# A four-part network on one core: smaller GpSimd share in the scanned layers, double-buffered norms, merged class-expert matmuls, weights fetched ahead

**Profile.** One profiled execution on the slowest core, in us unless ns is written; L12 is line 12 of the kernel. 1 busy time (PEld: TensorE's weight loads), 2 busy tenths in 40 slices (PEclk: granted clock), 3 DMA queues, 4 the chain that ended last, 5 costly groups with the idle time before them and its releaser, 6 DMA issues. The chain is left out here.

```text
span 19733.0 us, 188314 instructions
## 1 busy us (share of the span) xinstructions
PE 17533.9 (89%) x54582; PEld 9889.0 (50%) x54582; DVE 17496.0 (89%) x12183; ACT 12743.8 (65%) x25437; POOL 17596.1 (89%) x9862
## 2 busy tenths in 40 slices
PE   6679999999998998989999999999998989999979
PEld 3355545455554554545545455554554545555446
DVE  5649999999999999999999999999999999999932
ACT  6736666666666666666666666666666666666621
POOL 5539999999999999999999999999999999999910
PEclk7779999999999999999999999999999999999979
DMA  1113333333333333333333333333333333333310
GB/s 57 50 46 107 106 107 106 106 107 106 106 106 107 105 107 107 106 107 106 106 107 107 106 106 107 106 107 107 105 107 107 106 107 106 107 106 107 106 31 4
DMA packets 950637, 1930.80 MB, mean 98 GB/s; under 512 B 119772, under 2 KB 136296, under 8 KB 949064
## 3 DMA queue, kind: packets, MB, share of 16 engines
q1 hardware_dynamic: 949608, 1918.75, 35.0%
HBM read 1902.09 MB, written 16.22 MB: 97 GB/s over the span
## 5 line engine op out<-in xcount | busy, mean ns | idle before, releaser
L460 POOL TENSOR_TENSOR tw_W<-tw_dtu,tw_Bs 128x864 f32<-128x864 f32 x6144 | 12231.0, 2017 | 45.8 <-DVE tw_E L684 45.1
L752 PE MATMUL tw_y<-tw_G,ident 128*128 128x512 f32 (+1 forms) x24576 | 10317.6, 551 | 1404.1 <-DVE tw_G L696 802.3
L563 ACT ACTIVATE tw_E<-tw_dt,tw_A 128x288 f32<-128x288 f32 x17280 | 7756.3, 492 | 2901.4 <-DVE tw_G L696 2760.6
L684 DVE TENSOR_TENSOR_SCAN tw_E<-tw_E,tw_W 128x864 f32<-128x864 f32 x4224 | 8250.2, 1953 | 379.1 <-ACT tw_E L563 312.5
L752 PEld LDWEIGHTS tw_y<-tw_G,ident 128*128 128x128 f32 x24576 | 4574.7, 195 | 6247.4 <-issue 3539.4
L696 DVE TENSOR_TENSOR tw_G<-tw_E,tw_Cs 128x864 f32<-128x864 f32 x4224 | 4459.4, 1056 | 471.0 <-DVE tw_E L684 14.6
L469 POOL TENSOR_TENSOR tw_G<-tw_G,tw_Cs 128x864 f32<-128x864 f32 x1536 | 3095.6, 2015 | 359.5 <-DVE tw_G L682 353.8
L682 DVE TENSOR_TENSOR_SCAN tw_G<-tw_E,tw_W 128x864 f32<-128x864 f32 x1536 | 2990.4, 1947 | 48.8 <-ACT tw_E L563 48.2
L793 PE MATMUL tw_pairs<-tw_upad,tw_diag 128*128 128x288 f32 x9216 | 2475.3, 410 | 0.5 <-ACT tw_upad L606 0.5
L793 PEld LDWEIGHTS tw_pairs<-tw_upad,tw_diag 128*128 128x128 f32 x9216 | 1736.0, 189 | 666.9 <-ACT tw_upad L606 41.0
L620 ACT ACTIVATE tw_ucz<-tw_pairs,tw_vecs 128x288 f32<-128x288 f32 x1152 | 573.1, 498 | 1519.9 <-PE tw_pairs L793 1518.6
(11 more groups left out here) (236 smaller groups left out, 11199.5 us busy)
## 6 DMA issues: line engine op xcount, KB each, us to landing
tw_Bs<-tw_kept SPq DMA_DIRECT2D x3072, 288.0 KB, 4.4
tw_Cs<-tw_kept SPq DMA_DIRECT2D x3072, 288.0 KB, 3.6
fm_Bs<-fm_kept SPq DMA_DIRECT2D x64, 288.0 KB, 4.3
fm_Cs<-fm_kept SPq DMA_DIRECT2D x64, 288.0 KB, 3.6
tw_w_in<-in_t_w_in SPq DMA_DIRECT2D x24, 576.0 KB, 5.4
tw_kept<-tw_dbc SPq DMA_DIRECT2D x384, 36.0 KB, 2.6
em_x<-in_xT SPq DMA_DIRECT2D x4, 1728.0 KB, 8.2
tw_w_out<-in_t_w_out SPq DMA_DIRECT2D x24, 288.0 KB, 4.0
```

What stands on the lines that cost most here:

```text
L460: pool.tensor_tensor(W[:, n % RING, :].rearrange("p (c t) -> p c t", c=ND3), dtu[blk % 2][:, d, :].rearrange("p (c t) -> p c t", c=ND3), B ...
L563: last = act.activation(decay(n)[:, chunk(c)], dt[blk % 2][:, d, chunk(c)], ACT.Exp, scale=A[:, d, c, n % NST:n % NST + 1])
L684: dve.tensor_tensor_scan(h, h, w, 0.0, ALU.mult, ALU.add).then_inc(s["H_done"], 1)
L752: last = pe.matmul(y[:, lo:hi], B.ident[:], G[:, n % RING, lo:hi], start=False, stop=(n == STEPS - 1), skip_group_check=True)
```

**Starting point.**

| | before |
|---|---|
| time, median of 3 (lowest to highest) | 19738.95 us (19738.4 to 19740.52) |
| the profiled execution: its own time, its span | 19734.83 us, 19733.0 us |
| busy of the span | PE 17533.9 us (89%), DVE 17496.0 (89%), ACT 12743.8 (65%), POOL 17596.1 (89%) |
| mean granted TensorE clock | 0.96 |
| towers issue their first weight load at | 1235.64 us |
| first weight load of the norm behind the towers issued at | 18838.11 us |

**Computes.**

```python
h = tok(x)                                   # 64 images x 36 patches, 192 wide: 2304 tokens
h = h + mamba(layernorm(h))                  # one scan block
h = h + ffn0(layernorm(h))                   # 6 class tokens of each image through pairs of 5+5 experts, all others through one
h = h + towers(layernorm(h))                 # 24 bidirectional scan layers, then an RMS norm with weights
h = h + ffn1(layernorm(h))                   # 8 routed experts and a shared one

def _layer(carry, p):                        # of the towers
    hid, res = carry
    res = hid + res
    h = _rms(res, nw)                        # res * rsqrt(mean(res^2) + eps) * nw
    u, z = split(h @ ipw.T)
    yf = _ssm_dir(u, z, ...)                 # forward
    yb = _ssm_dir(u[:, ::-1], z[:, ::-1], ...)[:, ::-1]
    return ((yf + yb) @ opw.T, res)

def _ssm_dir(u, z, cw, cb, xw, dw, db, Al, Dv):
    uc = silu(causal_conv(u, cw, cb))
    dtr, Bm, Cm = split(uc @ xw.T)
    dt = softplus(dtr @ dw.T + db)
    # for each of 16 states n: H_n[t] = exp(-exp(Al_n) * dt[t]) * H_n[t-1] + dt[t]*uc[t]*Bm_n[t];  y += H_n * Cm_n
    return (y + uc * Dv) * silu(z)

# class token i of ffn0, PAIRS[i] = two (a, c)
eouts = [gelu(tok @ A1_W[a] + A1_b[a]) @ A2_W[c] + A2_b[c] for a, c in PAIRS[i]]
out_i = sum(eouts * gate_i)
```

**Patch.** Towers: the diagonals (`k...`) are built by ScalarE (four copies of 128x128 for each chunk and direction, six for `kD`) instead of GpSimd, in other steps of the window. Of the refinement of the inverse root, ScalarE does the square and the subtraction of 3 (`less`), GpSimd the two multiplications (`half`, and in `xn`). The steps of `POOLED` stand about three apart. Norms: all tiles have two buffers, and the mean, centring and squaring of block b+1 are issued before block b is finished; one activation table is loaded ahead. Class experts: tokens that use the same expert go through one matmul (128 or 192 columns instead of 64), and one VectorE instruction handles all users of an output expert. The weights of the class, patch and routed experts are held outside their stages and are fetched within the norm before, each with a semaphore of its own.

```diff
+        def var(blk):
+            return ps[0:KD, 1, blk % 2, :, 0:HB]
+        if weight_d is not None or fetch:
             @block.sync
             def _(sp):
-                sp.dma_start(nw[:], weight_d).then_inc(w_in, 16)
-                sp.wait_ge(w_in, 16)
+                if weight_d is not None:
+                    sp.dma_start(nw[:], weight_d).then_inc(w_in, 16)
+                for tile, source, loaded in fetch:
+                    sp.dma_start(flat(tile), source).then_inc(loaded, 16)
+                if weight_d is not None:
+                    sp.wait_ge(w_in, 16)
         @block.tensor
         def _(pe):
-            for blk in range(NBLK):
-                if centre:
-                    wait(pe, centred, ND * (done_c + blk))
-                    for hf in range(2):
-                        for k in range(ND):
-                            last = pe.matmul(ps[0:KD, 0, hf, 0:HB], B.mean_w[:],
-                                             src[:, k, blk * TB + hf * HB:blk * TB + (hf + 1) * HB],
-                                             start=(k == 0), stop=(k == ND - 1))
-                    last.then_inc(mean_done, 1)
-                pe.wait_ge(squared, done + blk + 1)
-                wait(pe, logged, 2 * (done + blk))
+            def means(blk):
+                if blk >= 2:
+                    pe.wait_ge(centred, ND * (done_c + blk - 1))
                 for hf in range(2):
                     for k in range(ND):
-                        last = pe.matmul(ps[0:KD, 1, hf, 0:HB], B.mean_w[:], sq[:, k, hf * HB:(hf + 1) * HB],
+                        last = pe.matmul(ps[0:KD, 0, blk % 2, hf, 0:HB], B.mean_w[:],
+                                         src[:, k, blk * TB + hf * HB:blk * TB + (hf + 1) * HB],
                                          start=(k == 0), stop=(k == ND - 1))
+                last.then_inc(mean_done, 1)
+            def variances(blk):
+                pe.wait_ge(squared, done + blk + 1)
+                if blk >= 2:
+                    pe.wait_ge(logged, 2 * (done + blk - 2) + 1)
+                for hf in range(2):
+                    for k in range(ND):
+                        last = pe.matmul(ps[0:KD, 1, blk % 2, hf, 0:HB], B.mean_w[:],
+                                         sq[:, blk % 2, k, hf * HB:(hf + 1) * HB], start=(k == 0), stop=(k == ND - 1))
                 last.then_inc(var_done, 1)
+            if centre:
+                means(0)
+            for blk in range(NBLK):
+                if centre and blk + 1 < NBLK:
+                    means(blk + 1)
+                variances(blk)
         @block.scalar
         def _(act):
-            for blk in range(NBLK):
+            def square(blk):
                 if centre:
                     act.wait_ge(centred, ND * (done_c + blk + 1))
-                wait(act, var_done, done + blk)
-                act.activation(sq[:], work[:, :, cols(blk)], ACT.Square).then_inc(squared, 1)
+                if blk >= 2:
+                    act.wait_ge(var_done, done + blk - 1)
+                act.activation(sq[:, blk % 2], work[:, :, cols(blk)], ACT.Square).then_inc(squared, 1)
+            act.preload_act_table_set(TABLES)
+            square(0)
+            for blk in range(NBLK):
+                if blk + 1 < NBLK:
+                    square(blk + 1)
                 act.wait_ge(var_done, done + blk + 1)
-                wait(act, scaled, done + blk)
-                act.activation(halves(veps[:]), var, ACT.Identity, bias=B.eps[0:KD, :]).then_inc(logged, 1)
+                if blk >= 2:
+                    act.wait_ge(scaled, done + blk - 1)
+                act.activation(halves(veps[:, blk % 2]), var(blk), ACT.Identity, bias=B.eps[0:KD, :]).then_inc(logged, 1)
                 act.wait_ge(logged, 2 * (done + blk) + 1)
-                act.activation(lnv[:], veps[:], ACT.Ln).then_inc(logged, 1)
+                act.activation(lnv[:, blk % 2], veps[:, blk % 2], ACT.Ln).then_inc(logged, 1)
                 act.wait_ge(logged, 2 * (done + blk) + 2)
-                act.activation(rstd[:], lnv[:], ACT.Exp, scale=-0.5).then_inc(rooted, 1)
+                act.activation(rstd[:, blk % 2], lnv[:, blk % 2], ACT.Exp, scale=-0.5).then_inc(rooted, 1)
         @block.vector
         def _(dve):
-            if weight_d is not None:
-                dve.wait_ge(w_in, 16)
-            for blk in range(NBLK):
+            def subtract(blk):
+                dve.wait_ge(mean_done, done_c + blk + 1)
+                for k in range(ND):
+                    dve.tensor_tensor(halves(dst[:, k, cols(blk)]), halves(src[:, k, cols(blk)]), mean(blk),
+                                      ALU.subtract).then_inc(centred, 1)
+            def finish(blk):
+                root = rstd[:, blk % 2]
                 if centre:
-                    dve.wait_ge(mean_done, done_c + blk + 1)
-                    for k in range(ND):
-                        dve.tensor_tensor(halves(dst[:, k, cols(blk)]), halves(src[:, k, cols(blk)]), mean,
-                                          ALU.subtract).then_inc(centred, 1)
                     dve.wait_ge(centred, ND * (done_c + blk + 1))
                 dve.wait_ge(rooted, done + blk + 1)
-                sharpen_root(dve, rstd[:], veps[:], lnv[:], refined, 3 * (done + blk))
-                both = rstd[:].unsqueeze(1).broadcast_to([KD, ND, TB])
+                sharpen_root(dve, root, veps[:, blk % 2], lnv[:, blk % 2], refined, 3 * (done + blk))
                 if weight_d is None:
+                    both = root.unsqueeze(1).broadcast_to([KD, ND, TB])
                     dve.tensor_tensor(dst[:, :, cols(blk)], work[:, :, cols(blk)], both, ALU.mult).then_inc(scaled, 1)
                 else:
...
+            if weight_d is not None:
+                dve.wait_ge(w_in, 16)
+            if centre:
+                subtract(0)
+            for blk in range(NBLK):
+                if centre and blk + 1 < NBLK:
+                    subtract(blk + 1)
+                finish(blk)
...
 PLAN = {
-    0: ["square", "scale"], 1: ["meansq", "kf0"], 2: ["o0", "xn", "kb0"], 3: ["o1", "A"],
-    4: ["u0", "kf1"], 5: ["cf0", "kb1"], 6: ["u1", "kf2"], 7: ["cb0", "kb2"], 8: ["u2"], 9: ["cf1"], 10: ["z0"],
-    11: ["cb1"], 12: ["z1"], 13: ["cf2"], 14: ["z2"], 15: ["cb2"], 17: ["silu"], 19: ["kD"],
+    0: ["square", "scale"], 1: ["meansq"], 2: ["o0", "half"], 3: ["o1", "less", "xn", "A", "kf0"],
+    4: ["u0", "kb0"], 5: ["cf0"], 6: ["u1", "kf1"], 7: ["cb0"], 8: ["u2", "kb1"], 9: ["cf1"], 10: ["z0", "kf2"],
+    11: ["cb1"], 12: ["z1", "kb2"], 13: ["cf2"], 14: ["z2"], 15: ["cb2"], 17: ["silu"],
     20: ["xf"], 21: ["xb"], 22: ["df0", "df1"], 23: ["df2", "db0"], 24: ["db1", "db2"], 25: ["plus"],
-    28: ["qf"], 29: ["qb"], 31: ["A>"],
+    28: ["qf"], 29: ["qb"], 30: ["kD"], 31: ["A>"],
 }
-POOLED = (6, 8, 10, 13, 17, 21, 23, 29)
+POOLED = (6, 9, 12, 15, 17, 20, 23, 29)
...
             def piece(name, b, lay, blk):
                 d, k = way(name), blk % 2
-                if name[0] == "k" and name != "kD":
-                    c = int(name[2])
-                    pool.wait_ge(s["w_x_in"], 64 * lay + 64)
-                    wait(pool, s["conv_full"], 6 * b)
-                    pool.tensor_tensor(diag[:, d * ND3 + c, :, :], B.ident[:].unsqueeze(1).broadcast_to([128, 4, 128]),
-                                       taps[:, d, c, 0:4].unsqueeze(2).broadcast_to([128, 4, 128]),
-                                       ALU.mult).then_inc(s["conv_diag"], 1)
-                elif name == "kD":
-                    pool.wait_ge(s["w_x_in"], 64 * lay + 64)
-                    wait(pool, s["sum_done"], STEPS * (b - 1) + NST + 1)
-                    pool.tensor_tensor(diagD[:], B.ident[:].unsqueeze(1).broadcast_to([128, 2 * ND3, 128]),
-                                       taps[:].rearrange("p d c k -> p (d c) k")[:, :, 4:5]
-                                       .broadcast_to([128, 2 * ND3, 128]), ALU.mult).then_inc(s["D_diag"], 1)
+                if name == "half":
+                    pool.wait_ge(s["root2_done"], b + 1)
+                    pool.tensor_tensor(spare[:], spare[:], veps[:], ALU.mult).then_inc(s["half_done"], 1)
                 elif name == "xn":
-                    pool.wait_ge(s["rstd_done"], b + 1)
+                    pool.wait_ge(s["less_done"], b + 1)
                     wait(pool, s["z_full"], 3 * b)
-                    pool.tensor_tensor(spare[:], rstd[:], rstd[:], ALU.mult).then_inc(s["refined"], 1)
-                    pool.wait_ge(s["refined"], 4 * b + 1)
-                    pool.tensor_tensor(spare[:], spare[:], veps[:], ALU.mult).then_inc(s["refined"], 1)
-                    pool.wait_ge(s["refined"], 4 * b + 2)
-                    pool.tensor_tensor(spare[:], spare[:], minus[0:KD, 1:2].broadcast_to([KD, TN]), ALU.add)\
-                        .then_inc(s["refined"], 1)
-                    pool.wait_ge(s["refined"], 4 * b + 3)
```

(239 more changed lines are left out.)

5 lines of the change are left out of this document (1 added, 4 removed), and 2 rows, old and new, of the table FIRST.

**Outcome.** Change in run time: -0.31%.

| | before | changed |
|---|---|---|
| median (lowest to highest) | 19738.95 us (19735.83 to 19744.76), 7 runs | 19677.67 us (19673.27 to 19681.5), 7 runs |
| ratio | | 0.9969, 95% interval 0.9959 to 0.9978 |
| the profiled execution's span | 19733.0 us | 19677.3 us |
| all stages outside the towers, by first and last instruction | 2136 us | 1913 us |
| the towers, from ScalarE's first instruction in them | 17597 us | 17764 us |

The change gains 61 us where 390 were forecast. The stages outside the towers gain 223 us; the towers, forecast 150 us shorter, are 167 us longer.

A forecast was written before the change was run, and what follows sets the result against it. VectorE was taken to set the pace in the towers, GpSimd close behind. Gains of 150 (towers), 80 (weight waits), 50 (class experts) and 110 (norms) sum to 390 us, so 19350 us, range 19190 to 19530.

The forecast's parts named there:

- 240 us outside the towers: Stages outside the towers: 80 us from hidden weight waits, 50 from the class experts and 110 from the norms.
- the five norms: Outside the towers: each takes about 61 us in a serial chain; overlapped, without repeated table loads, about 39: minus 110.
- The class experts: Outside the towers: first matmuls, 61.7 us, halved by merging; second set saves 15; minus 50 with fewer VectorE instructions.
- the hidden fetches: Three expert stages: weight waits of 39 us (routed) and an estimated 44 (the two others) all hidden, minus 80.
- the term of the towers: Towers: 150 us gained, about half of VectorE's movable waits, mainly scans waiting for ScalarE's decays, plus small gaps.
- a few stalls in a layer's last block: Towers, last block of each layer: the diagonals on ScalarE will cost a few stalls; no size given.
- GpSimd's relief mostly off the path: Towers: GpSimd loses about 470 us, mostly off the path, as VectorE hardly ever waits for W.
- The way in which the forecast feared to be wrong: Towers: ScalarE's extra 16 us a layer land on decays in full, 380 us, nothing gained there: 19880 us; slower 0.05.

**Why the prediction was wrong.**

The prediction gave 19350 us, from 240 us outside the towers and 150 inside; the kernel took 19677.67 us instead of 19738.95, a gain of 61.

The stages outside gained 223 us of the 240, so they were sized about rightly in sum. By the first and last instructions of each stage in the two traces the five norms went from 277 to 168 us, a gain of 109 where 110 were forecast. That this agrees so closely is luck: the norm with weights took 33 us before, not the 61 assumed for each, and gained only 6, while three of the others gained more than the 22 assumed. The class experts went from 145 to 62 us, of which 33 were their wait for weights and 50 the rest, mainly the merged work (the first set of matmuls went from 61.7 to 33.3 us, near the forecast half, the second from 46.6 to 17.3, twice the gain forecast). The patch expert gained 5 us and the routed experts 28, where 11 and 39 had been waits for weights: the hidden fetches gave some 66 us of the 80. Together these are 225 us; the whole stretch outside the towers shows 223.

The step that failed is the term of the towers: 150 us gained were forecast, and they lost 167. The forecast counted ScalarE's new work, diagonals and refinement of the root together, as some 16 us of busy time a layer on an engine with room, and a few stalls in a layer's last block. What the refinement costs by going back and forth between GpSimd and ScalarE stood in the sum at nothing. The moved operations were counted by their durations, and the chain that they belong to was not followed. In the changed kernel that chain is square on ScalarE, product on GpSimd, subtraction on ScalarE, two products on GpSimd, and each engine takes its part only when its turn in program order comes. In one block the subtraction, 0.52 us long, had to wait behind a decay that itself waited 1.66 us for VectorE, and GpSimd's next product, though GpSimd had fitted in another operation of 2.02 us meanwhile, waited 0.89 us for it (178 us over the towers). On average the normed input `xn` was ready 14.46 us into the block instead of 13.17, and TensorE waited 403 us for it over the towers instead of 155.

**The main cause of the measured outcome is this hand-over, and it costs in two ways, 325 us in all.** With the refinement back on GpSimd alone, and `xn` with it one step earlier, everything else as in the change, the kernel took 19352.68 us instead of 19677.67. The larger share is the clock: after waiting some 2.0 us for `xn`, TensorE fell to half clock in 118 of 192 blocks (in the block looked at, a mean of 0.62 granted over the next 4.5 us; the same four matmuls took 2.81 us instead of 1.61). With three useless matmuls in each block's wait and `xn` just as late, the clock stayed at 1.00 and the kernel took 19480.87 us, 197 less. The remaining 128 us go with the hand-over at full clock, so I read them as the lateness itself, though ScalarE's 185 us of square and subtraction went with it and the runs do not part the two. What speaks for the lateness is the chain of waits: from step 4 to step 17 TensorE has convolutions, projections and sums back to back, so a later start is passed to ScalarE's pieces, behind them to its decays, and so to VectorE, whose wait for decays fell from 419 to 153 us when the hand-over was undone.

Without the hand-over the towers took 17442 us, 155 less than before, against the 150 forecast. This agreement is in part luck, as the gain came in part from where the forecast did not look for it: the diagonals.

The Trainium skill, "TensorE: Matmul & The Clock Gate" (Part 1: The HAM clock gate), gives half and full as the two states of TensorE's clock gate; the traces agree, with only 0.5 and 1.0 in their records. Its section "HAM oscillation — how this bites in real kernels" says that waits between groups of matmuls can bring the half clock back in every round of a loop. This trace shows such a return in 118 rounds of 192, though its waits stand in nearly full stretches and not between short bursts.

The other parts of the change in the towers were gains. The diagonals: with the refinement and the pooled products as before, and only the diagonals on ScalarE, the last block of each layer fell from 95.25 to 91.33 us, 94 us in all (the kernel took 19407.29 us), so the few stalls feared of ScalarE's extra work stayed below what the move gave. The prediction had put GpSimd's relief mostly off the path. For the diagonals that was wrong, as 94 us came back of the 185 that they took: in the kernel before, six operations of 1.04 us stood in steps 1 to 7 of one block in eight, VectorE waited some 4 us ahead of the scans 10 to 13 of that block, and the average over the layer hides it. The new steps of the products that GpSimd makes gave nothing with the late `xn` (19676.03 us with the old ones), and 55 us with `xn` in time (19352.68 against 19407.29 us).

The way in which the forecast feared to be wrong, ScalarE's extra 16 us a layer landing on the decays in full, did not come about: ScalarE kept over half of that work, the diagonals, in the fastest kernel. Of the 325 us, 197 came back with ScalarE's work left as it was, so these are owed to where the operations stood in the chain and not to how long they were; for the other 128 that is likely and not shown.

**To carry to other kernels.**

When an operation is moved from a full engine to one with room, list the chain that it stands in and the place of each link in the program order of its engine: every hand-over can cost a wait for the other engine's turn, here longer than the moved operation itself (0.89 us for one of 0.52). Look in the trace for the engine whose work is released by that chain, and ask whether it has a full stretch behind it; there a late start may not be made good. For TensorE count also what the wait does to the granted clock, and read gains and losses by block and by step, since an average over a layer hid both the last block's 4.5 us, most of them the diagonals', and the clock.

**What the runs showed of the hardware.**

A wait of 2.0 us between matmuls could bring TensorE to half clock: it did in three fifths of the blocks. With waits of 0.6 us at the same place it happened in a single block of 192. The wait alone does not decide it: blocks that had begun at half clock waited 2.2 us, had had 0.2 us of idle time before instead of 1.1, and kept the full clock in all 73 cases. Which of these differences matters was not tested. Another half-clock stretch stands near the end of nearly every block, in the kernel before too (180 stretches in 192 blocks); what it costs was not tested either. Three useless matmuls in the wait, 1.62 us a block, shortened the kernel by 1% (19677.67 to 19480.87 us). A copy of 128x128 on ScalarE took 389 ns, and a set of four kept it busy for 1.26 us (181.5 us in 144 sets). GpSimd needed 1.04 us for the same, and the move still paid.
